# Gather indices written on ScalarE, filter and target expansion as row strips, exp/log table preloaded

### Which function is being tuned?

```python
# layer 0: messages from gathered nodes, then a GRU on the nodes
m_in = concatenate([h[src], edge_attr], axis=1)                  # 512 + 128 wide
m    = relu(m_in @ W1.T + b1) @ W2.T + b2
agg  = segment_sum(m, dst)
h_new = gru(agg, h)                                              # sigmoid, sigmoid, tanh
# layer 1: idx_i = src is where messages go, idx_j = dst is where they come from
t   = hs_hv[idx_j]                                               # 128 wide: scalar and 3 vector parts
hid = softplus(f_ij @ W1 + b1) - log(2)                          # 20 -> 32
Wij = (hid @ W2 + b2) * rcut                                     # 32 -> filters, 4 of 32 are used
agg = segment_sum(edge_products(t, Yr_ij, Wij), idx_i)           # 256 wide per edge
```

### What does the change do?

ScalarE, and not GpSimd, writes the index tiles of the gathers in layer 0's edge stage, one turn ahead of their use. In layer 1 the filter product, its bias and the target expansion become four products each, on 32 rows of the array and 128 columns, into four banks; the block-diagonal operands and their zeroing go. Both halves of a group's sums now share one bank, with the filter and the expansion between them on TensorE, and a wait for the first half's eviction. The GRU's parts come in the order r, z, n, and n uses one bank instead of two. ScalarE asks for one table set ahead of exp and log, at the start and after parts that use another table, and evicts the first sums before its exp.

```diff
-        g_blk = w1h[:, 0:2, :]
+        g_win = w1h[:, 0, 0:2 * P].rearrange("p (q m) -> p q m", q=2)
...
-        banks = [ctx.enter_context(nc.psum_tensor(f"bank{b}", [P, 512], f32)) for b in range(8)]
+        quad = ctx.enter_context(nc.psum_tensor("quad", [P, GT * 512], f32))
+        banks = [quad[:, u * 512:(u + 1) * 512] for u in range(GT)]
+        banks += [ctx.enter_context(nc.psum_tensor(f"bank{b}", [P, 512], f32)) for b in range(4, 8)]
+        by_tile = quad[:, :].rearrange("p (t x) -> p t x", t=GT)
+        filters, targets = by_tile[:, :, 0:P], by_tile[:, :, P:2 * P]
...
-        mean_bank, var_bank, table_bank = [[0, 6], [5, 5]], [[1, 7], [6, 6]], [[2, 3], [5, 7]]
+        mean_bank, var_bank, table_bank = [[0, 6], [6, 6]], [[1, 7], [7, 7]], [[2, 3], [6, 7]]
...
-            work = [("nodes", 0), ("nodes", 1)] + [(kind, j) for j in range(KC) for kind in ("n", "r", "z")]
+            work = [("nodes", 0), ("nodes", 1)] + [(kind, j) for j in range(KC) for kind in ("r", "z", "n")]
...
-                    sp.dma_start(g_blk[j * W:(j + 1) * W, q, j * P:(j + 1) * P], G_d[ds(base, W), :]).then_inc(e_g[q], 16)
+                    sp.dma_start(g_win[j * W:(j + 1) * W, q, :], G_d[ds(base, W), :]).then_inc(e_g[q], 16)
...
-            def gather(i, r, tiles):
+            def gather(i, r):
                 need(gp, c_seg, GT * (i - 1) + r + 1)
-                nc.gpsimd.tensor_copy(idx[:, r, :], tiles).then_inc(c_idx, 1)
                 gp.wait_ge(c_idx, GT * i + r + 1)
                 gp.sem_inc(pool_passed, 1)
                 for u in range(CU):
...
 
             def turn(i):
                 for r in range(GT):
-                    gather(i, r, src0[:, ds(i * (CU * GT), CU * GT)].rearrange("p (u j) -> p j u", j=GT)[:, r, :])
+                    gather(i, r)
 
             turn(0)
             with gp.Fori(1, CI) as i:
                 turn(i)
-            gather(CI, 0, src0[:, (NG - 1) * GT:NG * GT])
-            nc.gpsimd.memset(g_blk[:, :, :], 0.0).then_inc(blk_zeroed, 1)
+            gather(CI, 0)
...
-            def turn(i):
-                relu(i, 0, range(CU))
-                if not isinstance(i, int):
-                    strips_out(i - 1, GT * i)
-                for r in range(1, GT):
+            def index(i, r):
+                s.activation(idx[:, r, :], src0[:, ds(i * (CU * GT), CU * GT)].rearrange("p (u j) -> p j u", j=GT)[:, r, :], ACT.Copy).then_inc(c_idx, 1)
+
+            def turn(i, quads=GT):
+                for r in range(GT):
                     relu(i, r, range(CU))
-
+                    if r < quads:
+                        index(i + 1, r)
+                    if r == 0 and not (isinstance(i, int) and i == 0):
+                        strips_out(i - 1, GT * i)
+
+            act.wait_ge(edges_ready, 1)
+            for r in range(GT):
+                index(0, r)
             turn(0)
-            with act.Fori(1, CI) as i:
+            with act.Fori(1, CI - 1) as i:
                 turn(i)
+            turn(CI - 1, 0)
+            s.activation(idx[:, 0, :], src0[:, (NG - 1) * GT:NG * GT], ACT.Copy).then_inc(c_idx, 1)
...
+            s.preload_act_table_set("natural_log_exp_and_others")
 
             def step(it, q):
                 g = it + 2
                 for c, kind, j in PLAN.get(it - 1, []):
-                    if kind == "z":
+                    if kind == "n":
                         candidate(c, j)
+                if any(kind in ("z", "n", "var") for c, kind, j in PLAN.get(it - 1, [])):
+                    s.preload_act_table_set("natural_log_exp_and_others")
                 if inside(g):
                     act.wait_ge(e_hid, g + 1)
                     need(act, e_hs, g - 1)
-                    s.activation(hid_abs[:, q, :], banks[0][:, 0:P], ACT.Abs, bias=fb1[:, :]).then_inc(e_abs, 1)
+                    s.activation(hid_abs[:, q, :], banks[5][:, 0:P], ACT.Abs, bias=fb1[:, :]).then_inc(e_abs, 1)
                 if inside(it):
                     for j in range(GT):
                         need(act, scat[j], 16 * (it - 2))
                     s.activation(idx[:, it % 3, :], rank[:, it * GT:(it + 1) * GT], ACT.Copy).then_inc(e_idx, 1)
+                if inside(it):
+                    act.wait_ge(e_st, 2 * it + 1)
+                    s.activation(sums[it % 3][:, 0:2, :].rearrange("p t m -> p (t m)"), banks[4][:, :], ACT.Copy).then_inc(e_out, 1)
                 if inside(g):
                     act.wait_ge(e_abs, g + 1)
                     s.activation(hid_abs[:, q, :], hid_abs[:, q, :], ACT.Exp, scale=-1.0).then_inc(e_ex, 1)
-                if inside(it):
-                    act.wait_ge(e_st, 2 * it + 1)
-                    s.activation(sums[it % 3][:, 0:2, :].rearrange("p t m -> p (t m)"), banks[3][:, :], ACT.Copy).then_inc(e_out, 1)
                 if inside(g):
                     act.wait_ge(e_ex, g + 1)
                     s.activation(hid_abs[:, q, :], hid_abs[:, q, :], ACT.Ln, bias=1.0).then_inc(e_ln, 1)
...
             def candidate_sums(c, j):
-                bank = banks[5 + j % 2]
-                pe.wait_ge(d_agg2, c + 1)
-                if j >= 2:
-                    pe.wait_ge(d_t, KC * c + j - 1)
-                gate_sum(bank[:, NC:NC + size(c)], whh, 2, j, hT[:, :, chunk(c)], True, True)
-                gate_sum(bank[:, 0:size(c)], wih, 2, j, aggT[:, 0:KC, chunk(c)], True, True).then_inc(d_n, 1)
+                need(pe, d_t, KC * c + j)
+                gate_sum(banks[6][:, NC:NC + size(c)], whh, 2, j, hT[:, :, chunk(c)], True, True)
+                gate_sum(banks[6][:, 0:size(c)], wih, 2, j, aggT[:, 0:KC, chunk(c)], True, True).then_inc(d_n, 1)
 
             def gate_sums(c, j, part):
                 o = banks[7][:, NC * part:NC * part + size(c)]
+                pe.wait_ge(d_agg2, c + 1)
...
             def hidden_product(q, done):
                 for j in range(GT):
-                    last = mm(banks[0][j * F:(j + 1) * F, 0:P], fw1[:, :], feat_in[:, q, j * P:(j + 1) * P], start=True, stop=True)
+                    last = mm(banks[5][j * F:(j + 1) * F, 0:P], fw1[:, :], feat_in[:, q, j * P:(j + 1) * P], start=True, stop=True)
                 last.then_inc(done, 1)
 
-            def filter_product(bank, q, done):
-                mm(banks[bank][:, :], ones3[:, :], fb2_row[:, :], start=True, stop=False)
-                mm(banks[bank][:, :], hid[:, q, :], fw2[:, :], start=False, stop=True).then_inc(done, 1)
+            def filter_product(q, done):
+                for j in range(GT):
+                    mm(filters[:, j, :], ones3[j * F:j * F + 3, :], fb2_row[j * F:j * F + 3, :], start=True, stop=False)
+                for j in range(GT):
+                    last = mm(filters[:, j, :], hid[j * F:(j + 1) * F, q, :], fw2[j * F:(j + 1) * F, :], start=False, stop=True)
+                last.then_inc(done, 1)
+
+            def expansion(q, done):
+                for j in range(GT):
+                    last = mm(targets[:, j, :], oh_T[j * W:(j + 1) * W, q, :], g_win[j * W:(j + 1) * W, q, :], start=True, stop=True)
+                last.then_inc(done, 1)
 
             def equal_sums(q, half, done):
                 for j in range(2 * half, 2 * half + 2):
-                    last = mm(banks[3 + half][:, (j % 2) * MSG:(j % 2 + 1) * MSG], eq[q][:, j, :], msg[q][:, j, :], start=True, stop=True)
+                    last = mm(banks[4][:, (j % 2) * MSG:(j % 2 + 1) * MSG], eq[q][:, j, :], msg[q][:, j, :], start=True, stop=True)
                 last.then_inc(done, 1)
 
             def step(it, q):
...
                     pe.wait_ge(e_f[q], 16 * (g // 2) + 16)
                     need(pe, e_max, g)
                     hidden_product(q, e_hid)
+                if inside(it):
+                    pe.wait_ge(e_msg, it + 1)
+                    pe.wait_ge(e_eq, it + 1)
+                    need(pe, e_out, 2 * it)
+                    equal_sums(q, 0, e_st)
                 g = it + 1
                 if inside(g):
                     pe.wait_ge(e_hs, g + 1)
                     need(pe, e_msg, g)
-                    filter_product(2, 1 - q, e_fil)
+                    filter_product(1 - q, e_fil)
                     pe.wait_ge(e_oht, g + 1)
                     pe.wait_ge(e_g[1 - q], 64 * (g // 2) + 64)
-                    mm(banks[1][:, :], oh_T[:, 1 - q, :], g_blk[:, 1 - q, :], start=True, stop=True).then_inc(e_exp, 1)
-                g = it
-                if inside(g):
-                    pe.wait_ge(e_msg, g + 1)
-                    pe.wait_ge(e_eq, g + 1)
-                    for k in range(2):
-                        need(pe, e_out, 2 * g - 1 + k)
-                        equal_sums(q, k, e_st)
+                    expansion(1 - q, e_exp)
+                if inside(it):
+                    pe.wait_ge(e_out, 2 * it + 1)
+                    equal_sums(q, 1, e_st)
```

More of the change, by code:

```diff
@@ L76, in graph_kernel @@
         fb1 = sb("fb1", [P, 1])
[L77 to L83, removed]
+        fw2 = sb("fw2", [P, P])
```

(48 more changed lines are left out.)

### Where does the old version spend its time?

One profiled execution on the slowest core, in us unless ns is written; L12 is line 12 of the kernel. 1 busy time (PEld: TensorE's weight loads), 2 busy tenths in 40 slices (PEclk: granted clock), 3 DMA queues, 4 the chain that ended last, 5 costly groups with the idle time before them and its releaser, 6 DMA issues.

```text
span 1398.0 us, 21239 instructions
## 1 busy us (share of the span) xinstructions
PE 1181.7 (85%) x4937; PEld 681.7 (49%) x4937; DVE 868.4 (62%) x2396; ACT 690.0 (49%) x1176; POOL 847.6 (61%) x739
## 2 busy tenths in 40 slices
PE   6968898889888987876998999899989998777356
PEld 4523333333333333764775577557756775444155
DVE  6667777777767775233567566755775677766302
ACT  1124444444444444013567566746675767766224
POOL 2067776776767674000667787777677877888810
PEclk9999999999999999886999999989999999988778
DMA  8478888888888884001566676666666766777661
GB/s 267 175 229 255 272 260 261 255 276 260 269 248 271 260 269 154 1 0 35 81 83 90 98 105 91 97 97 94 88 97 98 109 97 100 109 109 106 74 181 59
DMA packets 193781, 212.49 MB, mean 152 GB/s; under 512 B 40055, under 2 KB 166396, under 8 KB 192946
## 3 DMA queue, kind: packets, MB, share of 16 engines
q0 software_dynamic: 72576, 127.44, 45.0%
q1 hardware_dynamic: 118722, 82.08, 20.5%
q10 hardware_dynamic: 2416, 2.18, 0.6%
HBM read 157.41 MB, written 54.18 MB: 151 GB/s over the span
## 4 chain that ended last, share of the span: by engine, by line
PE 37%; POOL 20%; issue 19%; DMA 10%; DVE 8%; ACT 4%; POOLq 1%; SPq 0%; DVEq 0%; ACTq 0%
POOL slots L406 17%; PE bank L1194 12%; DMA acc_d<-slots,idx 5%; PE bank L1252 5%; PE bank L1248 5%; PE bank L1268 3%; PE bank L1188 3%; PE bank L1080 2%; DMA acc_d<-edges,idx 2%; POOL acc_d L442 2%; PE bank L1247 1%; POOL idx L402 1%; DMA slots<-P_d,idx 1%; DMA xT<-xT_in 1%; PE bank L1243 1%
## 5 line engine op out<-in xcount | busy, mean ns | idle before, releaser
L442 POOL DMA_INDIRECT acc_d<-slots,idx x216 | 341.8, 1582 | 221.5 <-ACT slots L589 149.4
L406 POOL DMA_INDIRECT slots<-P_d,idx x324 | 311.1, 960 | 143.2 <-issue 78.5
L1117 PE MATMUL bank<-w1e,ea 128*128 128x512 f32 x648 | 310.0, 617 | 58.4 <-DVE slots L807 52.5
L503 ACT ACTIVATE slots<-slots 128x512 f32<-128x512 f32 x324 | 198.8, 630 | 268.1 <-DVE slots L807 268.1
L807 DVE TENSOR_TENSOR slots<-slots,bank 128x512 f32<-128x512 f32 x324 | 207.3, 680 | 121.1 <-DMA slots<-P_d,idx 120.8
L1117 PEld LDWEIGHTS bank<-w1e,ea 128*128 128x128 f32 x648 | 113.7, 191 | 242.5 <-DVE slots L807 172.0
L442 POOL DMA_INDIRECT acc_d<-edges,idx x108 | 169.1, 1566 | 55.0 <-issue 33.1
L1252 PEld LDWEIGHTS bank<-slots 128*128 128x128 f32 x648 | 129.2, 199 | 63.0 <-issue 47.1
L1252 PE MATMUL bank<-slots 128*128 128x256 f32 x648 | 158.1, 388 | 1.7 <-DVE slots L964 1.7
L1194 PE MATMUL bank<-hT,big 128*128 128x256 f32 (+1 forms) x480 | 111.1, 373 | 1.8 <-DVE aggT L894 1.8
L1194 PE MATMUL bank<-aggT,big 128*128 128x256 f32 (+1 forms) x480 | 110.9, 373 | 0.0
(11 more groups left out here) (175 smaller groups left out, 1462.8 us busy)
## 6 DMA issues: line engine op xcount, KB each, us to landing
ea<-eaT_in SPq DMA_DIRECT2D x81, 256.0 KB, 4.5
key_row<-keys_d SPq DMA_DIRECT2D x162, 128.0 KB, 3.6
big<-gates_in SPq DMA_DIRECT2D x19, 328.0 KB
acc_d<-aggT SPq DMA_DIRECT2D x4, 1408.0 KB, 10.8
slots<-P_d,idx POOLq DMA_INDIRECT x324, 4.6
w1h<-dst_d SPq DMA_DIRECT2D x324, 8.0 KB
w1h<-G_d SPq DMA_DIRECT2D x324, 16.0 KB
big<-acc_d SPq DMA_DIRECT2D x20, 256.0 KB, 6.0
```

Source lines behind the costliest of these rows:

```text
L406: gp.indirect_dma_start(slots[:, CU * r + u, :], None, P_d[:, :], bass.IndirectOffsetOnAxis(ap=idx[:, r, u:u + 1], axis=0)).then_inc(gathe ...
L442: gp.indirect_dma_start(acc_d[j], bass.IndirectOffsetOnAxis(ap=idx[:, q, j:j + 1], axis=0), sums[q][:, j, :], None, compute_op=ALU.add).th ...
L503: s.activation(slots[:, CU * r + u, :], slots[:, CU * r + u, :], ACT.Relu).then_inc(c_relu, 1)
L1117: mm(banks[u][:, :], ea[:, r % 2, u * P:(u + 1) * P], w1e[:, :], start=True, stop=True).then_inc(c_e, 1)
```

### How fast was the old version?

| what | before |
|---|---|
| time, median of 3 runs (lowest to highest) | 1396.25 us (1395.7 to 1397.43) |
| the profiled execution: time, span | 1399.87 us, 1398.0 us |
| TensorE (PE) busy | 1181.7 us, 85% of the span |
| VectorE (DVE) busy | 868.4 us, 62% |
| ScalarE (ACT) busy | 690.0 us, 49% |
| GpSimd (POOL) busy | 847.6 us, 61% |
| chain that ended last, by engine | PE 37%, POOL 20%, issue 19%, DMA 10%, DVE 8%, ACT 4% |
| layer 0's edge stage | about 85 to 560 us |
| GRU of chunk 0, layer 1's first table | about 560 to 640 us |
| layer 1's steps | about 640 to 1336 us |

### What was expected?

The prediction took GpSimd to bound layer 0's edge stage and TensorE layer 1's steps with node work. It summed 1396 - 36 (layer 0) - 42 (strips) - 2 (table loads) = 1316 us, range 1286 to 1350.

### Did it help?

The kernel now needs 5.4% less time.

The changed kernel takes 1319.7 us (median of 4 runs, 1316.7 to 1327.25) against 1396.16 us for the kernel before, now with a fourth run; the ratio is 0.9459, 95% interval 0.9417 to 0.9501.

A forecast was written before the change was run, and what follows sets the result against it.

The forecast's parts named there:

- Layer 0: Layer 0's edge stage: without GpSimd's index copy and wait, a group goes from 5.7 to 5.25-5.3 us, about 36 us saved.
- The strips: Layer 1's 64 node-work steps: TensorE loses about 1.5 us, GpSimd's scatters bound at 7.5; 0.65 us a step saved, 42 us.
- The table: Layer 1's steps: dropped table loads, 2.6 us of ScalarE a step, shorten a mostly non-last chain, adding perhaps 2 us.
- The forecast's way to a loss: Layer 1: strips don't overlap and TensorE waits for ScalarE's copy; 0.8 us on 64 steps, about 1410 us; slower 0.05.

### Why was the prediction right in its sum and wrong in some of its terms?

The main cause of the gain is two parts that act in different stages: moving the gathers' index copies from GpSimd to ScalarE alone took the kernel from 1397.34 to 1354.23 us (43.1 us), and the row strips with their banks and order of products alone took it to 1350.46 us (46.9 us). Asking early for the exp/log table gave part of that back. Alone it made the kernel 1400.04 us. In the whole change its reload stands ahead of two results that ScalarE hands on: the softplus's abs (to VectorE) and the copy of the first half of the sums out of its bank, the first eviction (to TensorE and GpSimd). With the reload moved behind both, and nothing else changed, the whole change took 1290.26 us in place of 1319.7 us.

- Layer 0. The forecast was that GpSimd sets the pace, that without its copy and the wait a group goes from 5.7 to 5.25 or 5.3 us, 36 us in all. The mechanism held. The size was 43.1 us with this part alone; groups came every 5.80 us before, every 5.16 us in the changed kernel (groups 5 to 77). So both ends of the term were off by about 0.1 us a group, in the same direction for the gain; why TensorE's handovers cost less than assumed was not tested. In the chain of waits of the changed kernel this stage is now TensorE's products of edge features and the loads of these features, 15% and 6% of the whole span.
- The strips. The forecast was that TensorE loses about 1.5 us a step and GpSimd's scatters take over at 7.5 us, 42 us over the 64 steps with node work. The strips alone took 43.9 us off those steps (544.6 to 500.7), so the size was right for them, but in part by luck. A step went from 8.51 to 7.82 us, where the forecast took about 8.15 and 7.5. The strips did take 1.64 us a step off TensorE (filter, expansion and bias: 236.1 to 103.3 us over 81 steps), but the sums over equal sources, now in two halves with a wait between them, took 224.7 us in the changed kernel for 158.1 before, 0.82 us a step that the forecast left out. In the whole change only 18.1 us were left of the gain: over the 64 steps TensorE's busy time fell from 503.3 to 448.2 us, but its idle time rose from 41.3 to 78.3 us.
- The table. This is the step that failed: the dropped loads "shorten a chain that is mostly not the last, and add perhaps 2 us". It counted the loads that go, 162 in layer 1's steps, and didn't ask where the 35 that remain would stand. They were put ahead of the abs and of the first eviction. Moved behind both, and nothing else changed, the 64 steps went from 526.5 to 498.3 us: the place cost 28 us there. Moved behind the abs alone, they still took 522.2 us. TensorE's idle time for the first eviction over these steps was 49.1 us, 51.1 us with the load behind the abs alone, and 15.8 us with it behind both; GpSimd's waits for the same eviction were 52.1 us in the changed kernel and 17.9 us with the load behind both, and which of the two set the pace stays open. The new order of the GRU's parts also brought 15 loads ahead of tanh that the kernel before did not have. The load is 1.28 us in every row, which is also the figure of the Trainium skill, "ScalarE: Activation LUTs", section "What ACT_TABLE_LOAD costs". That section adds about 1.38 us of drain to each switch of tables; this trace shows none, as tanh ended at 657.89 us, the load ran from 657.91 us, and the abs began at 659.20 us. The count alone did not tell the price.
- The forecast's way to a loss, TensorE waiting in each step for ScalarE's copy because both halves of the sums share a bank, did come about in part, as these 49.1 us; its other half, strips that don't overlap, did not. With the reload moved, a step of 7.8 us is near the 7.5 us that GpSimd's four scatters take (1.58 us each and 0.30 us ahead of each), and the 17.9 us that GpSimd still waits for the eviction come to about the difference over 64 steps. The same skill's "TensorEngine Tiling (Array Packing)", section "PSUM Bottleneck", says that after a speedup of TensorE by 4 the copy out of its banks may become the bottleneck. The trace bears that out only in part: the filter's strips were 2.4 times faster (105.5 to 44.0 us), and TensorE's idle time for the copy, 1.83 us in one step, was 0.40 us once the load stood behind a copy that itself takes 0.59 us.
- The tail. It was not in the sum. The chunks after layer 1 run abs, exp and log in the chain, and both loads stood in it. One chunk of the chain before (L628 is the exp's load, and the 1.26 us of "issue" are the log's, which the chain does not name) and one after:

```profile
1366.46 1.74 PE bank L1310 x8
1368.23 0.38 ACT slots L626
1368.63 1.28 ACT L628
1369.92 0.42 ACT slots L628
1370.40 1.26 issue
```

```profile
1286.87 1.73 PE quad L1329 x8
1288.59 3.57 PE quad L1321 x32
1292.16 1.73 PE bank L1337 x8
1293.89 1.73 PE quad L1329 x8
```

  A chunk goes from 8.4 us (1358.04 to 1366.46) to 7.0 us, and TensorE's products for the next chunk (L1321), which ran beside those loads before, become part of the chain. From the last step's first scatter to the end it is 71.7 and 62.7 us; with the early table alone it is 60.8 us, so this gain is the table's.

The sum 36 + 42 + 2 = 80 came within 4 us of the measured 76.5 (1316 us forecast, 1319.7 us measured) by luck, because the errors cancel. By the two traces the 64 steps gave 18.1 us for the 42 of the strips and the 2 of the table; layer 0 gave 42.7 us for 36, and the tail 9.0 us and layer 1's start 8.1 us for nothing counted. Why layer 1 starts 8 us sooner was not tested; with the strips alone it does too (97.0 to 89.2 us), so it came for the most part with the strips, their banks or the new order of the GRU's parts. A second half of the sums in a bank of its own was not tried.

### What carries over to other kernels?

When an engine copies an index tile for its own DMA, look at the wait behind the copy, and not at the copy: 0.79 us against 0.2 us here. When two results share a buffer, look at everything that stands ahead of the copy that frees it. Place a table load by what the in-order engine hands on next: behind the results that other engines wait for, and ahead of the one function that needs it. A forecast that adds up parts should be checked part by part, since a good sum can hide a part that costs time.

### What did the runs show that was not expected?

- A load of a table that ScalarE needs anyway can be dearer when it is asked for early: with 35 loads ahead of the abs and the first eviction the first 64 steps took 526.5 us, with 147 loads behind them (the strips without the early table) 500.7 us.
- The chain of waits can name the wrong releaser. In the changed kernel it has, before the reload at 657.91 us:

```profile
654.27 3.63 DMA acc_d<-slots,idx
657.91 1.28 ACT L587
```

  But ScalarE's own lines of the timeline show a tanh from 657.38 to 657.89 us right ahead of it: the load followed in order and waited for no scatter. A reading by the chain alone would have blamed the scatters.
- In the last steps the granted clock was 0.80 in the kernel before (1230 to 1330 us) and 0.58 in the changed one (1195 to 1267 us), so TensorE ran there mostly at the lower of its two levels (1.2 and 2.4 GHz); it was busy 61% and 49% of those stretches. No loss of time shows: steps 65 to 81 took 121.6 and 120.9 us. GpSimd sets their pace: in the changed kernel's 72 us it was busy 58.0 us with 37 scatters, and 0.30 us stand ahead of each.
- The load showed no idle time around it: it began 0.02 us after the tanh ended, and the abs began 0.01 us after the load.
